# Moving small weight loads, halving the number of bank copies, splitting the negatives and moving two small operations to GpSimd in a kernel of gated convolutions and experts

### Which function is being tuned?

```python
# x: (4, 128, 128, 128), channels last
def _L0_conv_ref(x, A_kernel, B_kernel, gate_A_kernel, gate_B_kernel, W_out, b_out, T):   # circular 7x7 convolutions by FFT
    ...
    gate_A = jax.nn.sigmoid(ifft_real(gA_f[None] * x_f))
    gate_B = jax.nn.sigmoid(ifft_real(gB_f[None] * x_f))
    a_t = a_spatial * gate_A        # a_spatial is nonzero in one corner of each image only
    b_t = b_spatial * gate_B
    # T = 8 equal steps of h = c*h + v, by a scan in the log domain
    log_z = -jax.nn.softplus(-gate_seq)
    log_coeffs = -jax.nn.softplus(gate_seq)
    log_values = log_z + jnp.log(jax.nn.softplus(h_tilde_seq) + EPS)
    ...
    return h_final @ W_out + b_out

def _L0_ffn_ref(x, router_w, router_b, expert_w, expert_b):   # 8 experts, the 2 best of each token
    router_probs = jax.nn.softmax(x @ router_w + router_b, axis=-1)
    top_p, top_i = jax.lax.top_k(router_probs, K)
    top_p = top_p / jnp.sum(top_p, axis=-1, keepdims=True)
    expert_out = jnp.einsum('bnd,edc->bnec', x, expert_w) + expert_b
    gathered = jnp.take_along_axis(expert_out, top_i[..., None], axis=2)
    return jnp.einsum('bnk,bnkc->bnc', top_p, gathered)

x = x + _L0_conv_ref(_ln_c(x), ...)
t = _to_tokens(x)
t = t + _L0_ffn_ref(_ln_t(t), ...)
```

### Which lines change?

The loads of W_out, the two biases b_out and router_b and the corner of the image are issued after the seventh and eighth blocks of the image, no longer ahead of the fifth; the maxima of the weights wait only for the three loads that they read. The odd blocks leave PSUM in one copy of two banks per engine, where each engine made two copies of one bank. The absolute values of the value chunks are taken by VectorE for odd chunks below 14 and by ScalarE for all others, where ScalarE took chunks 0 to 13 and VectorE 14 and 15; VectorE's order in the gates is also changed (softplus ahead of value). TensorE runs 38 filler products ahead of the mixture, 36 before. In the mixture, the product of -mean and 1/deviation becomes two operations on GpSimd (minus_mean, mean_root), and the sum of the two shares (share_sum) also goes to GpSimd; some pieces are due a turn or two earlier or later.

```diff
--- before.py
+++ after.py
@@ -203,6 +203,7 @@
         halves = sb("halves", [128, MD, LNB, 2], f32)
+        nmean = sb("nmean", [128, 2, R], f32)
         hdiff = sb("hdiff", [128, LNB], f32)
...
@@ -233,6 +234,7 @@
         weights_in = sem("weights_in")
+        maxima_in = sem("maxima_in")
         corner_in = sem("corner_in")
...
@@ -301,6 +303,7 @@
         nmr2 = sem("nmr2")
+        nmean_ready = sem("nmean_ready")
         wscl_ready = sem("wscl_ready")
...
@@ -339,11 +342,19 @@
 
-        NW_IN = 6
+        NW_IN, NM_IN = 3, 3
         CORNER_STEPS = [q for q in range(Q) if q * R // BH > BW - 1 - KS]
...
         CORNER_TURN = 12
-        LAST_V, H_PIECES = CHUNKS - 2, 4
+        H_PIECES = 4
+
+        def negative_on_v(m):
+
+            return m % 2 == 1 and m < CHUNKS - 2
+
+        def negatives(m, on_v):
+
+            return sum(1 for k in range(m) if negative_on_v(k) == on_v)
 
...
@@ -357,13 +368,18 @@
 
-        def odd_blocks(rb, q):
-
-            return XN[:, q * QC:(q + 1) * QC, :, rb * WB + PAIRS:(rb + 1) * WB]
+        def odd_blocks(rb, half):
+
+            return XN[:, half * C // 2:(half + 1) * C // 2, :, rb * WB + PAIRS:(rb + 1) * WB]
 
...
             return PY[q].rearrange("p (c h b) -> p c h b", c=QC, h=2)
+
+        def odd_banks(half):
+
+            banks = PS[:, 4 + half * QB // 2:4 + (half + 1) * QB // 2].rearrange("p k n -> p (k n)")
+            return banks.rearrange("p (c h b) -> p c h b", c=C // 2, h=2)
 
...
@@ -379,13 +395,13 @@
         PROJ_COPY = 90
-        LOG_VAR, ROOT, MEAN_ROOT, NORM_A, NORM_B, TURN_X, X_HIGH, X_LOW = 75, 72, 70, 66, 63, 52, 51, 42
+        LOG_VAR, ROOT, MINUS, MEAN_ROOT, NORM_A, NORM_B, TURN_X, X_HIGH, X_LOW = 75, 72, 74, 70, 65, 62, 52, 51, 42
         ROUTER, ROUTE, LARGEST, GAP, PLACES, GAP_EXP, ONE_HOT = 33, 34, 30, 27, 24, 26, 20
-        SHARE_SUM, SHARE_A, SHARE_B, SPREAD, SPREAD_SUM = 23, 22, 18, 20, 17
+        SHARE_SUM, SHARE_A, SHARE_B, SPREAD, SPREAD_SUM = 24, 21, 19, 17, 16
         W_SCALE, W_HIGH, SPREAD_LOW, TURN_W, W_COPY, BIAS, START_SUM = 14, 12, 12, 8, 9, 3, 3
...
         VECTOR_STEPS = 4
-        FILLERS = 36
+        FILLERS = 38
         TURNS = range(-TURN_H, (Q + 2) * R * QUARTERS)
...
@@ -418,16 +434,11 @@
             ln_load(3)
-            sp.dma_start(we_raw, expert_w.rearrange("e d c -> d e c")).then_inc(weights_in, 16)
-            sp.dma_start(rw_raw, router_w).then_inc(weights_in, 16)
-            sp.dma_start(w_raw, W_out).then_inc(weights_in, 16)
+            sp.dma_start(we_raw, expert_w.rearrange("e d c -> d e c")).then_inc(maxima_in, 16)
+            sp.dma_start(rw_raw, router_w).then_inc(maxima_in, 16)
 
             sp.dma_start(eb_raw[0:96], bass.AP(tensor=expert_b.tensor, offset=0, ap=[[0, 3 * R], [C, E], [1, C]]))\
-              .then_inc(weights_in, 16)
-            sp.dma_start(brd, bass.AP(tensor=b_out.tensor, offset=0, ap=[[0, 128], [1, C]])).then_inc(weights_in, 16)
-            rb_src = bass.AP(tensor=router_b.tensor, offset=0, ap=[[0, 128], [0, R], [1, E]])
-            sp.dma_start(rb4[:, :, :], rb_src).then_inc(weights_in, 16)
-            sp.dma_start(cx, xcorner.rearrange("(t p) c -> p t c", t=2)).then_inc(corner_in, 16)
+              .then_inc(maxima_in, 16)
             for k in range(4, XB):
...
@@ -458,7 +469,14 @@
             zero_rows(J0 + KS, JT)
-            for k in range(XB, LN_STEPS):
+            ln_load(XB)
+            sp.dma_start(cx, xcorner.rearrange("(t p) c -> p t c", t=2)).then_inc(corner_in, 16)
+            sp.dma_start(w_raw, W_out).then_inc(weights_in, 16)
+            ln_load(XB + 1)
+            sp.dma_start(brd, bass.AP(tensor=b_out.tensor, offset=0, ap=[[0, 128], [1, C]])).then_inc(weights_in, 16)
+            rb_src = bass.AP(tensor=router_b.tensor, offset=0, ap=[[0, 128], [0, R], [1, E]])
+            sp.dma_start(rb4[:, :, :], rb_src).then_inc(weights_in, 16)
+            for k in range(XB + 2, LN_STEPS):
                 ln_load(k)
...
@@ -540,6 +558,7 @@
 
+            g.wait_ge(maxima_in, 16 * NM_IN)
             g.wait_ge(weights_in, 16 * NW_IN)
...
@@ -572,6 +591,25 @@
 
+            def minus_mean(n):
+
+                g.wait_ge(ag2, n + 1)
+                wait_from_one(g, nmr2, n - 1)
+                g.tensor_scalar(nmean[:, n % 2], mv[:, n % MD, 0:R, 0], -1.0, None, ALU.mult).then_inc(nmean_ready, 1)
+
+            def mean_root(n):
+                g.wait_ge(rstd2, n + 1)
+                g.wait_ge(nmean_ready, n + 1)
+                wait_from_one(g, xc2_ready, 2 * (n - 1))
+                g.tensor_tensor(nmr[:, n % 2, 0:R], nmean[:, n % 2], rstd[:, n % 4, 0:R], ALU.mult).then_inc(nmr2, 1)
+
+            def share_sum(n):
+
+                g.wait_ge(e_ready, n + 1)
+                wait_from_one(g, w1_ready, n)
+                g.tensor_scalar(wden[:, :], eg2[:, :], 1.0, sc[:, ISE:ISE + 1], ALU.add, ALU.mult)\
+                 .then_inc(wden_ready, 1)
+
             def fix_corner(n):
...
@@ -654,7 +692,7 @@
 
-            pieces = ((residual, RESIDUAL), (fix_corner, FIX), (spread, SPREAD), (spread_sum, SPREAD_SUM), (spread_low, SPREAD_LOW),
+            pieces = ((minus_mean, MINUS), (mean_root, MEAN_ROOT), (share_sum, SHARE_SUM), (residual, RESIDUAL), (fix_corner, FIX), (spread, SPREAD), (spread_sum, SPREAD_SUM), (spread_low, SPREAD_LOW),
                       (final, FINAL))
...
@@ -702,9 +740,8 @@
             def odd_copy(rb):
-                for q in range(0, QB, 2):
-                    a.wait_ge(odd_turned, rb * QB + q + 1)
-                    a.activation(odd_blocks(rb, q), odd_bank(q), ACT.Copy).then_inc(odd_a, 1)
+                a.wait_ge(odd_turned, rb * QB + QB // 2)
+                a.activation(odd_blocks(rb, 0), odd_banks(0), ACT.Copy).then_inc(odd_a, 1)
 
...
@@ -757,10 +794,10 @@
             def exp_neg(m):
-                if m < LAST_V:
-                    a.wait_ge(neg, m + 1)
+                if negative_on_v(m):
+                    a.wait_ge(neg_v, negatives(m + 1, True))
                 else:
-                    a.wait_ge(neg_v, m - LAST_V + 1)
+                    a.wait_ge(neg, negatives(m + 1, False))
                 a.activation(t_l[:, m % VD], t_l[:, m % VD], ACT.Exp, scale=-1.0).then_inc(expn, 1)
...
@@ -770,7 +807,7 @@
                 for stage, behind in ((gate_e, 0), (gate_l, 1), (negative, 2), (gate_s, 1), (exp_neg, 2), (log_one, 2)):
-                    if 0 <= t - behind < (LAST_V if stage == negative else CHUNKS):
+                    if 0 <= t - behind < CHUNKS and not (stage == negative and negative_on_v(t - behind)):
                         stage(t - behind)
...
@@ -874,7 +911,7 @@
                 v.wait_ge(kernels_in, 16 * 4)
-                v.wait_ge(weights_in, 16 * NW_IN)
+                v.wait_ge(maxima_in, 16 * NM_IN)
                 v.wait_ge(consts, 5)
...
@@ -1001,16 +1038,16 @@
             def odd_copy(rb):
-                for q in range(1, QB, 2):
-                    v.wait_ge(odd_turned, rb * QB + q + 1)
-                    v.tensor_copy(odd_blocks(rb, q), odd_bank(q)).then_inc(odd_v, 1)
+                v.wait_ge(odd_turned, (rb + 1) * QB)
+                v.tensor_copy(odd_blocks(rb, 1), odd_banks(1)).then_inc(odd_v, 1)
 
...
                 ln_variance(k)
-            ln_bias(0)
+                if k == 1:
+                    ln_bias(0)
             for k in range(LN_STEPS):
...
@@ -1075,8 +1112,8 @@
             for t in range(CHUNKS + 3):
-                for stage, behind in ((denominator, 0), (value, 1), (negative, 1), (softplus, 3)):
-                    if (LAST_V if stage == negative else 0) <= t - behind < CHUNKS:
+                for stage, behind in ((denominator, 0), (softplus, 3), (value, 1), (negative, 1)):
+                    if 0 <= t - behind < CHUNKS and (stage != negative or negative_on_v(t - behind)):
                         stage(t - behind)
...
@@ -1108,17 +1145,13 @@
 
-            def mean_root(n):
-                v.wait_ge(rstd2, n + 1)
-                wait_from_one(v, xc2_ready, 2 * (n - 1))
-                v.scalar_tensor_tensor(out=nmr[:, n % 2, 0:R], in0=mv[:, n % MD, 0:R, 0], scalar=-1.0,
-                                       in1=rstd[:, n % 4, 0:R], op0=ALU.mult, op1=ALU.mult).then_inc(nmr2, 1)
-
             def x_low(n):
...
             def route(n):
+                if n == 0:
+                    v.wait_ge(weights_in, 16 * NW_IN)
                 v.wait_ge(router_done, n + 1)
...
@@ -1151,12 +1184,6 @@
                 ins.then_inc(oh_ready, 1)
-
-            def share_sum(n):
-
-                v.wait_ge(e_ready, n + 1)
-                v.tensor_scalar(wden[:, :], eg2[:, :], 1.0, sc[:, ISE:ISE + 1], ALU.add, ALU.mult)\
-                 .then_inc(wden_ready, 1)
 
...
@@ -1188,8 +1215,8 @@
             pieces = ((x_low, X_LOW), (residual, RESIDUAL), (first_stat, STAT_A), (second_stat, STAT_B),
-                      (moments, MOMENTS), (mean_root, MEAN_ROOT), (route, ROUTE), (largest, LARGEST), (share_gap, GAP),
```

(10 more changed lines are left out.)

### What does the profiler show before the change?

One profiled execution on the slowest core, in us unless ns is written; L12 is line 12 of the kernel. 1 busy time (PEld: TensorE's weight loads), 2 busy tenths in 40 slices (PEclk: granted clock), 3 DMA queues, 4 the chain that ended last, 5 costly groups with the idle time before them and its releaser, 6 DMA issues.

```text
span 326.2 us, 9182 instructions; the slowest of 8 cores (319.0 to 326.2 us)
## 1 busy us (share of the span) xinstructions
PE 237.8 (73%) x2241; PEld 154.4 (47%) x2241; DVE 256.3 (79%) x1017; ACT 244.3 (75%) x681; POOL 177.8 (55%) x338
## 2 busy tenths in 40 slices
PE   0000656868999999967879888897988987787780
PEld 0000312326999999636755454554554543333220
DVE  2709899994247767764877999999999999999872
ACT  2435989992498999933977888988998987866661
POOL 8700000007999871160043667886777887766784
PEclk9999966599999999976978999999999999999998
DMA  7562421450466652392000000000010100000010
GB/s 169 165 246 85 131 72 23 137 209 3 138 190 211 202 210 92 88 341 88 0 3 1 3 32 35 35 32 4 32 36 33 35 34 32 15 23 35 32 65 33
DMA packets 13315, 27.32 MB, mean 84 GB/s; under 512 B 4601, under 2 KB 6159, under 8 KB 13263
## 3 DMA queue, kind: packets, MB, share of 16 engines
q1 hardware_dynamic: 13263, 26.74, 25.0%
HBM read 21.81 MB, written 4.93 MB: 82 GB/s over the span
## 4 chain that ended last, share of the span: by engine, by line
PE 33%; DVE 29%; issue 20%; DMA 6%; SPq 4%; ACT 4%; DVEq 2%; POOL 1%; POOLq 0%; ACTq 0%
PE PS L1255 12%; DVE work L1177 10%; PE PS L1282 5%; PE PS L1330 4%; DMA hs<-xb 4%; DVE stats L957 3%; PE PS L1332 3%; PE PS L1331 3%; DVE mi L1143 3%; DMA toep<-tap_table 2%; DVE XN L1000 2%; PE PS L1220 2%; PE PS L1264 1%; PE PS L1221 1%; DVE XN L1006 1%
## 5 line engine op out<-in xcount | busy, mean ns | idle before, releaser
L815 ACT ACTIVATE work<-PS,wsel 128x128 f32<-128x128 f32 x256 | 83.9, 369 | 18.1 <-PE PS L1332 16.7
L1177 DVE SCALAR_TENSOR_TENSOR work<-PS,wsel,work 128x128 f32<-128x128 f32 x256 | 82.8, 337 | 9.3 <-PE PS L1332 5.0
L1330 PE MATMUL PS<-weh,XN 128*128 128x512 f16 x128 | 48.8, 381 | 23.5 <-DVE work L1177 22.1
L1255 PE MATMUL PS<-toep,XN 128*128 128x48 f16 (+1 forms) x1152 | 54.5, 212 | 1.6 <-DVE XN L1006 1.0
L1255 PEld LDWEIGHTS PS<-toep,XN 128*128 128x128 f16 x1152 | 54.2, 100 | 2.1 <-issue 2.1
L1332 PE MATMUL PS<-weh,XN 128*128 128x512 f16 x128 | 49.0, 382 | 0.0
L1331 PE MATMUL PS<-wel,XN 128*128 128x512 f16 x128 | 48.9, 382 | 0.0
L612 POOL TENSOR_TENSOR work<-work 128x512 f32<-128x512 f32 x32 | 40.6, 1269 | 3.4 <-ACT work L815 3.2
L1330 PEld LDWEIGHTS PS<-weh,XN 128*128 128x128 f16 x128 | 12.5, 97 | 44.4 <-issue 36.6
L516 POOL MEMSET cga<- 128x49 f32 x1 | 0.1, 140 | 61.0 <-ACT cxT L734 61.0
L1220 PE MATMUL PS<-XN,perm 128*128 128x512 f16 x40 | 19.6, 489 | 12.8 <-DVE XN L1000 6.0
(11 more groups left out here) (158 smaller groups left out, 611.0 us busy)
## 6 DMA issues: line engine op xcount, KB each, us to landing
toep<-tap_table SPq DMA_DIRECT2D x64, 169.8 KB
hs<-xb SPq DMA_DIRECT2D x10, 512.0 KB, 6.5
XN<-xt SPq DMA_DIRECT2D x8, 512.0 KB, 9.6
y<-work SPq DMA_DIRECT2D x16, 256.0 KB, 2.0
raw<-expert_w SPq DMA_DIRECT2D x1, 512.0 KB
tap_table<-toep SPq DMA_DIRECT2D x2, 238.0 KB, 9.2
hs<-xb SPq DMA_DIRECT2D x1, 320.0 KB, 3.1
tap_table<-work SPq DMA_DIRECT2D x16, 14.9 KB, 2.3
```

Source lines behind the costliest of these rows:

```text
L815: ins = a.activation(ys[:, r, e * C:(e + 1) * C], PY[2 * (r % 2) + 1][:, e * C:(e + 1) * C], ACT.Copy, scale=wsel[:, n % TD, r, HALF + e:H ...
L1177: v.scalar_tensor_tensor(out=acc[:, n % OD, r], in0=PY[2 * (r % 2)][:, e * C:(e + 1) * C], scalar=wsel[:, n % TD, r, e:e + 1], in1=acc[:, ...
L1255: ins = p.matmul(into[:, :, :, lo:hi], XN[:, c, xl, s * WB:s * WB + NBLK], taps[:, :, :, u:u + hi - lo, wl], start=t == 0, stop=t == len(t ...
L1330: p.matmul(bank, hi, wh[s], start=True, stop=False)
```

### How long did it take before?

| | |
|---|---|
| median of 3 runs | 327.57 us (326.35 to 328.56) |
| the profiled execution's own time | 327.76 us |
| span of its slowest core | 326.2 us |
| spans of all 8 cores | 319.0 to 326.2 us |
| busy share: TensorE, VectorE, ScalarE, GpSimd | 73%, 79%, 75%, 55% |

### What happened to the run time?

The edit saved 3.2% of the run time.

The changed kernel took 316.93 us, the median of 4 runs (314.0 to 317.77), against 326.96 us (325.13 to 328.56, 4 runs) for the kernel before on the same chip: a ratio of 0.968, 95% interval 0.960 to 0.976. The span of the slowest core fell from 326.2 to 315.8 us, and the mean span of the eight cores from 322.0 to 311.7 us.

The account below looks back on a forecast made before the run. VectorE was taken to bound the mixture, over 40% of the span, with ScalarE next. From 327.6 us, 9 (mixture), 2 (front) and 0.7 (gates) were subtracted: about 316 us, 308 to 324 in 8 of 10 cases.

Parts of the forecast that it names:

- the steps of the mixture: Mixture: two small operations leave VectorE for GpSimd, counted as 0.6 us for each of 15 steps, 9 us.
- the front: Ahead of the convolutions: earlier fifth block of the image and copies of two banks, counted as 2 us in all.
- an estimated 3 us earlier: Front: fifth block, for which VectorE waits, comes 3 us earlier with four small loads no longer ahead in the queue.
- The discount for the copies of two banks: Front: copies of two banks save a little each but free their banks later, so 2 us in all is counted.
- 0.6 us won in each of 15 steps of the mixture: Mixture: 1.5 us a step leaves VectorE, but ScalarE comes next, so only 0.6 us a step is counted, 9 us.
- VectorE was the fullest engine: Mixture: VectorE bounds it, 9.69 of 10 us busy, against 8.62 for ScalarE and 7.34 for GpSimd.
- little under 9 us, with ScalarE near full: Mixture: a step of about 9.5 to 10 us can fall this far, since ScalarE bounds next.
- The gates: Gates: taking the absolute value off ScalarE for odd chunks shortens only the backlog behind the last chunk, 0.7 us.
- the filler products: Ahead of the mixture on TensorE: they end before the last softplus and cost nothing.
- The way to the other side: Mixture: late GpSimd results stall VectorE and ScalarE, 14 steps at 0.4 us more, 333 us; slower by over 1%: 0.04.

### Why the total was right and its terms were not

The prediction forecast 316 us (308 to 324), and 316.93 us was measured. The total held by luck, because wrong sizes cancelled: it took 9 us from the steps of the mixture, 2 us from the front and nothing from the filling of the mixture, and the traces show 1.9, 5.0 and 2.5 us.

**The main cause of the gain is the fifth block of the image, which comes earlier.** With W_out, both biases and the corner loaded behind it, its load is issued at 8.8 us and not at 12.2, and takes 7.9 us and not 11.7. VectorE, which sat idle for it, works through from there to the convolutions, which start at 72.1 us and not at 77.1 on the mean of the cores. With these loads alone put back in their old place the convolutions start at 77.1 us again, and the kernel takes 321.66 us instead of 316.93: 4.7 of the 10 us. The second cause is the move of two small operations to GpSimd: with it alone taken back the kernel takes 318.12 us. The time is that of the slowest core and scatters by 3 to 4 us from run to run; the mean over all cores and runs is steadier. It is 322.0 us before and 311.5 us after, 317.0 with the loads put back and 314.3 with the mixture put back, so 5.5 us of the 10.5 go with the loads and 2.9 with the mixture. The other 2 us no single run with one part put back shows: with 36 fillers the mean is 311.7 us, with the absolute values put back 311.6, and in the one run with one-bank copies 309.2.

**The step of the prediction that failed first: the fifth block "an estimated 3 us earlier", 2 us in all for the front.** The difference of issue was right, 3.4 us. Left out was that the load itself gets shorter, by another 3.8 us. In the second slice of the old profile the queues moved 165 GB/s, and in the new one 304 GB/s (slices of 8 us, from about 8 to 16 us): the old order spent that time on small loads (W_out, b_out, router_b and the corner, 0.4 to 1.3 us each to issue), and the block then ran beside the two stores of zeros for the table of taps, issued at 14.1 us. With the old order alone put back the load took 10.98 us, so the order makes 3.1 of the 3.8 us; how these divide between the small loads and the stores stays open. The discount for the copies of two banks was too large: with one-bank copies put back the convolutions start at 71.4 us and not at 71.7 to 72.1, so the copies cost 0.3 to 0.7 us at most, as far as one run can tell.

**The second step that failed: 0.6 us won in each of 15 steps of the mixture by moving the two small operations off VectorE, 9 us.** That VectorE was the fullest engine was right, and so was the reading that two small operations, the sum of a token's two shares and the product of its mean and its 1/deviation, cost 813 and 682 ns for four numbers a partition. What the prediction did not ask is why they cost that. They were waiting inside the instruction for GpSimd: the sum of shares ran from 208.77 to 210.12 us and GpSimd's 1.28 us addition from 208.82 to 210.10. Such a stall belongs to the moment and not to the operation. In all, 169 of these operations took more than 0.35 us on the eight cores, and each ended 0.02 to 0.03 us behind the end of an instruction of GpSimd. With the two gone, VectorE's one-hot pair (two comparisons that mark the two experts of each token) reaches the same place in GpSimd's list, grows from 184 to 489 ns each, and ends with GpSimd's addition. An account of one step, from start to start on VectorE: the sum of shares frees 1.27 us (208.77 to 210.04) and the mean's product 0.42 (210.30 to 210.72); the one-hot pair takes 0.83 more (1.03 us to the next start and not 0.20); and three weighings of one tile that now follow each other directly take 1.16 us from start to end of their slot and not 0.78. Each weighing adds to the result of the one before and waits for its semaphore, which is the likely reason; no run isolates it. The sum is 1.27 + 0.42 - 0.83 - 0.38 = 0.48 us, and the step fell from 10.06 to 9.60 us, by 0.46. In later steps of the old kernel the sum of shares happened to miss GpSimd (0.26 us instead of 1.35), the mean's product waited in its place (1.03 us instead of 0.50), and most of these steps took 9.5 us, so there nothing was won. Hence 1.9 us over the stretch. With both operations put back on VectorE the stretch took 1.4 us longer (145.7 us against 144.3).

The decisive experiment, one run, left all instructions of VectorE as they are and cut only GpSimd's residual addition to a quarter of its channels: the one-hot operations went from 489 to 241 ns on the mean, in one step of the middle the pair lost 0.66 us and the step as much (9.60 to 8.94 us), and the stretch went from 144.3 to 137.7 us. That is the step of "little under 9 us, with ScalarE near full" that the prediction had counted on (ScalarE is busy for 8.50 of 9.00 us there): it is within reach of the engines, but not while VectorE waits for GpSimd. The Trainium skill, SBUF — State Buffer, section "SBUF: two separate sides", states it as a rule: the port pair that VectorE and GpSimd share is an exclusive lock held for the whole instruction, and a VectorE operation in a 2-port perf mode needs it, as does one with two SBUF inputs against a GpSimd operation that reads SBUF. By that rule moving an operation that waits for GpSimd cures nothing if its neighbour reads two SBUF tiles, as the one-hot comparison does; the traces agree with the lock (all 152 one-hot operations over 0.35 us ended 0.04 to 0.05 us behind an instruction of GpSimd). That the sum of shares, with one SBUF tensor, ran in such a mode is not shown here.

**The gates:** 0.7 us was forecast, 0.8 measured, and with the absolute values and VectorE's order in the gates put back the gates took 0.6 us longer (10.1 against 9.5 us). This step was right. That the filler products, which TensorE runs ahead of the mixture, cost nothing was right as well; 36 instead of 38 gave 316.97 us.

**What the prediction left out: the filling of the mixture,** from the first transposition to the first expert product, 25.6 us before and 23.1 after on the mean of the cores. About half of the 2.5 us is the move to GpSimd: with the two operations back on VectorE the filling took 24.3 us, and no core under 23.2 us where the changed kernel has six near 22. There the mean's product took 1.22 us behind an addition of GpSimd, what hangs on it came late, and TensorE waited 1.80 us (1.60 before) on every core where it waits 0.75 us after the change; in the 3 us behind that wait core 0 had a granted clock of 0.54, and 1.00 in the changed kernel. The rest goes with TensorE's clock at the start of the filling. In the seven microseconds from 143 us, four of the eight cores of the old kernel had a granted clock of 0.50 or 0.51 (1.2 GHz) and two more were at 0.79 and 0.81; in the changed kernel, from 136 us, six of eight had 1.00 (2.4 GHz). The row of core 0, before and then after (the eighth column is the clock):

```profile
143.00:150.00 7.00, 5.32 (x25) 4.71 (x25) 2.07 (x10) 1.47 (x3) 1.28 (x4) 0.51 0.63 225
```

```profile
136.00:143.00 7.00, 4.54 (x36) 3.92 (x36) 3.29 (x14) 2.08 (x5) 1.81 (x5) 1.00 0.90 309
```

Which part of the change did that is not settled. Neither the fillers nor the absolute values do it alone: with either put back five cores of eight stayed at 1.00 in the first 7 us and the filling took 23.1 and 23.2 us. And it varies without them: with the loads put back, which leaves this stretch as it is, only two cores stayed there. As the time is that of the slowest core, one core that is cold there is enough to lose it again: core 6 of the profiled run was cold, took 27.7 us for its filling, and set the 315.8 us where the others ended between 309.5 and 312.6.

**The way to the other side, that VectorE and ScalarE stall for what now passes through GpSimd, did not come:** the sum of shares is ready on GpSimd 0.7 us before VectorE asks for it (199.60 against 200.28 us), and GpSimd has 8.0 of 9.6 us in work.

### What carries over to other kernels?

Ask of a small operation that is dear for its size what it waited for inside: if it ends with an instruction of GpSimd, moving it away frees the wait for its neighbour, and the cure is to shorten or shift GpSimd's instruction, or to keep operations with two SBUF inputs away from it. Order the loads ahead of the first full stretch by who needs them first; small loads that nobody needs yet cost their issue time and the bandwidth that stays unused meanwhile. And check a sum of terms by stages once the result is there: a right total proves none of its terms.

### What did the runs show of the hardware?

- A VectorE operation on 128x4 numbers took 0.21 to 1.35 us in one and the same kernel, as GpSimd was between additions or in one. The wait is in the instruction's duration and not in the engine's idle time, so VectorE looked busy for 9.69 of 10 us.
- Weighings that each wait for the result of the one before start 0.45 us apart when nothing lies between them; an operation behind a weighing that does not wait for it starts 0.26 us after it. A short independent operation between two of them is nearly free. This is read from the timelines alone; no run was made for it.
- A copy of two PSUM banks from float32 to float16 took VectorE 1.23 us, two copies of one bank 1.28 us.
- A wait of TensorE late in the filling was 1.59 to 1.81 us on all cores of the two kernels with the small operations on VectorE, and 0.75 us in the changed kernel. Behind 1.80 us the granted clock was 0.54 for 3 us on core 0, behind 0.75 us it was 1.00.
- The same program starts the filling with some cores at half clock and others at the full one, and how many differs between nearly equal programs: three, two and none of the eight took more than 24.5 us for the filling in the runs with 36 fillers, with 38, and with one-bank copies.
